# An expert layer's v × (tanh + 1): one vector operation in place of two pool operations, and the second product four places behind

## The edit

The two GpSimd operations and their buffer tmp_s go. Right behind v, in the same place, VectorE computes (tanh + 1) × v in place, and signals the same event as the second GpSimd operation did. The W2 product of a chunk stands four places behind the chunk's first product, where it stood six behind.

```diff
-W2_LAG = 6
+W2_LAG = 4
...
-            def swiglu(it, m):
-
-                need(pool, it, "E", "vv", m)
-                if m:
-                    need(pool, it, "E", "gg", m - 1)
-                done("E", "gs", pool.tensor_tensor(tmp_s[:], act_t[:, m % 2, :], vg[:, m % 2, :], ALU.mult))
-                need(pool, it, "E", "gs", m)
-                done("E", "gg", pool.tensor_tensor(vg[:, m % 2, :], tmp_s[:], vg[:, m % 2, :], ALU.add))
-
             def step(it):
                 for p in range(PLACES):
                     if runs("B", it) and 5 <= p < 8 * NP + 5:
                         norm(it, p - 5)
-                    if runs("E", it):
-                        for m in range(NM):
-                            if p == chunk_place(m) + 3:
-                                swiglu(it, m)
...
+            def e_silu(it, m):
+
+                need(dve, it, "E", "vv", m)
+                done("E", "gg", dve.scalar_tensor_tensor(
+                    out=vg[:, m % 2, :], in0=act_t[:, m % 2, :], scalar=1.0, in1=vg[:, m % 2, :],
+                    op0=ALU.add, op1=ALU.mult))
...
                             if p == chunk_place(m) + 2:
                                 e_product(it, m)
+                                e_silu(it, m)
```

More of the change, by code:

```diff
@@ L255, in program @@
         tmp_u = sb("tmp_u", [P, S])
-        tmp_s = sb("tmp_s", [P, S])
         vg = sb("vg", [P, 2, S])
@@ L335, in program @@
                      vlc=1, vlg=1, aex=1, vgt=1, agh=1, vgl=1, chain=N_CHAIN["D"]),
-            E=events("E", xin=1, aG=NE, at=NM, vu=NM, vv=NM, gs=NM, gg=NM, pw2=NM, vmod=1, ays=1, vx=1),
+            E=events("E", xin=1, aG=NE, at=NM, vu=NM, vv=NM, gg=NM, pw2=NM, vmod=1, ays=1, vx=1),
             F=events("F", vz=1, ah=2, vhl=1, aV=4, vV=4, chain=N_CHAIN["F"]),
```

## What the kernel has to compute

```python
h1 = _lora_in(xf, W1, b1, A1, B1)
h3 = _lora_in(xf, W3, b3, A3, B3)
g = jax.nn.silu(h1) * h3
y_e = _lora_out(g, W2, b2, A2, B2)
y = jnp.einsum('te,ted->td', gates, y_e)
```

## Where the time went without the edit

| | before |
|---|---|
| median time, 3 runs | 1774.9 us |
| span of the profiled execution | 1774.5 us |
| TensorE matmul busy | 1507.8 us (85%) |
| VectorE busy | 1139.1 us (64%) |
| ScalarE busy | 848.7 us (48%) |
| GpSimd busy | 688.8 us (39%) |
| chain that ended last, by engine | PE 64%, DVE 18%, ACT 8%, issue 7%, POOL 1% |

### One profiled run, no edit

How to read it: one execution, slowest core, us unless ns; L and a number is a source line. 1 busy time by engine, 2 the same in 40 slices (tenths; PEclk the granted TensorE clock), 3 DMA queues, 4 the chain that set the end, 5 groups by cost and what they waited for, 6 DMA issues and landing times.

```text
span 1774.5 us, 25319 instructions
## 1 busy us (share of the span) xinstructions
PE 1507.8 (85%) x6961; PEld 977.4 (55%) x6961; DVE 1139.1 (64%) x2853; ACT 848.7 (48%) x1990; POOL 688.8 (39%) x781
## 2 busy tenths in 40 slices
PE   5997669898899979997899979997889988997885
PEld 3663345664556555664556555664556555655552
DVE  4235666676668576685768586685758585657553
ACT  1102236564456545564456545564556454645561
POOL 1003514561445334461445334552346344632240
PEclk9859979999899989999899989998999989998998
DMA  4130000000000000000000000000000000000000
GB/s 141 28 95 6 1 6 1 1 1 7 1 1 7 2 8 1 1 7 8 1 1 7 2 8 1 7 1 8 1 1 7 1 1 1 7 1 1 1 7 6
DMA packets 20474, 17.49 MB, mean 10 GB/s; under 512 B 5893, under 2 KB 16602, under 8 KB 20186
## 3 DMA queue, kind: packets, MB, share of 16 engines
q1 hardware_dynamic: 20314, 15.59, 3.0%
HBM read 13.49 MB, written 2.10 MB: 9 GB/s over the span
## 4 chain that ended last, share of the span: by engine, by line
PE 64%; DVE 18%; ACT 8%; issue 7%; POOL 1%; DVEq 1%; DMA 1%; SPq 0%; ACTq 0%; POOLq 0%
PE psum L1409 10%; PE psum L1393 9%; PE psum L1338 5%; PE psum L1283 5%; PE psum L1284 4%; PE psum L1285 4%; PE psum L1386 3%; PE psum L1436 3%; PE psum L1384 3%; PE psum L1421 3%; DVE ql L1039 3%; PE psum L1313 2%; PE psum L1314 2%; DVE negmax L1055 2%; ACT arena L716 2%
## 5 line engine op out<-in xcount | busy, mean ns | idle before, releaser
L581 POOL TENSOR_TENSOR arena<-arena,rden 128x512 f32<-128x512 f32 (+3 forms) x512 | 361.7, 731 | 570.8 <-DVE rden L1062 570.8
L1055 DVE TENSOR_REDUCE negmax<-psum 128x1 f32<-128x512 f32 (+3 forms) x512 | 250.2, 489 | 241.8 <-PE psum L1386 223.5
L716 ACT ACTIVATE arena<-psum,negmax 128x512 f32<-128x512 f32 (+3 forms) x512 | 268.9, 525 | 203.0 <-DVE negmax L1055 165.6
L590 POOL TENSOR_TENSOR tmp_s<-act_t,vg 128x512 f32<-128x512 f32 x128 | 164.6, 1286 | 459.9 <-DVE vg L988 459.6
L1393 PE MATMUL psum<-ident,arena 128*128 128x128 f32 x1280 | 247.9, 293 | 60.6 <-DVE ql L1039 59.5
L1384 PE MATMUL psum<-khl,qh 128*128 128x512 f32 (+3 forms) x512 | 219.7, 429 | 71.2 <-ACT arena L716 51.5
L1393 PEld LDWEIGHTS psum<-ident,arena 128*128 128x128 f32 x1280 | 154.1, 144 | 211.1 <-issue 110.5
L724 ACT ACTIVATE arena<-psum 128x512 f32<-128x512 f32 (+1 forms) x256 | 126.1, 493 | 198.7 <-PE psum L1393 196.8
L1409 PE MATMUL psum<-arena 128*64 128x128 f32 (+3 forms) x1024 | 195.3, 459 | 22.4 <-ACT arena L724 7.8
L1386 PE MATMUL psum<-khl,ql 128*128 128x512 f32 (+3 forms) x512 | 191.6, 374 | 0.0
L1384 PEld LDWEIGHTS psum<-khl,qh 128*128 128x128 f32 x512 | 100.5, 196 | 144.7 <-ACT arena L716 77.7
(11 more groups left out here) (235 smaller groups left out, 2721.0 us busy)
## 6 DMA issues: line engine op xcount, KB each, us to landing
x<-in_L_attn_input_seq SPq DMA_DIRECT2D x8, 256.0 KB, 2.8
arena<-in_L_ffn_w_out SPq DMA_DIRECT2D x2, 1024.0 KB, 5.5
out_x<-arena SPq DMA_DIRECT2D x8, 256.0 KB, 2.3
arena<-in_L_attn_qkv_w SPq DMA_DIRECT2D x1, 1536.0 KB, 8.0
arena<-in_L_ffn_W SPq DMA_DIRECT2D x1, 1024.0 KB, 5.9
wo<-in_L_attn_out_w SPq DMA_DIRECT2D x1, 512.0 KB, 9.8
act_t<-in_L_wmod SPq DMA_DIRECT2D x1, 384.0 KB
vg<-in_L_wmod SPq DMA_DIRECT2D x1, 384.0 KB
```

The source lines that it names most:

```text
L581: done("B", "gP", pool.tensor_tensor(p, p, rden[:, n // 8 % 2, n % 8:n % 8 + 1].broadcast_to([P, (q + 1) * P]), ALU.mult))
L590: done("E", "gs", pool.tensor_tensor(tmp_s[:], act_t[:, m % 2, :], vg[:, m % 2, :], ALU.mult))
L716: done("B", "aex", act.activation(prob[:, h, P_AT[q]:P_AT[q] + (q + 1) * P], src[:, 0:(q + 1) * P], ACT.Exp, bias=negmax[:, n // 8 % 2, n ...
L1055: done("B", "vnm", dve.reduce_max(negmax[:, n // 8 % 2, n % 8:n % 8 + 1], src[:, 0:(q + 1) * P], AX_X, negate=True))
```

## Forecast, written ahead of the run

TensorE was taken to bound most of an iteration, VectorE the part with the layer norms. Plus 22 us (added operation), minus 32 (VectorE waits), minus 5 (TensorE stalls and clock): about 15 us less, 1760 us, range 1732 to 1795.

## On the chip

The kernel now needs 3.6% more time.

The changed kernel takes 1843.4 us (median of 4 runs, 1839.1 to 1846.6) against 1778.1 us for the kernel before (median of 4: the three runs named ahead and one of 1784.0): a ratio of 1.0358, 95% interval 1.0328 to 1.0388. It is slower by 3.6%, and outside the range given.

The account below looks back on a forecast made before the run.

Parts of the forecast that it names:

- The removed GpSimd work frees VectorE: Around each iteration's first chunks, VectorE's exposed waits for GpSimd go: 4 us per iteration, 32 us over eight.
- The price of the added operation: One more VectorE operation per chunk, 88 us in all, a quarter of it exposed: plus 22 us.
- The net of the two: Whole kernel: plus 22 us for the added operation, minus 32 and minus 5 us given back, about 15 us less.
- the lost slack: At four places W2 has less slack behind a late VectorE; set off against its 11.1 us lost to GpSimd.
- which I take as even: W2 product on TensorE: most of its 11.1 us loss to GpSimd goes, less slack at four places offsets it.
- The clock: TensorE stalls less and falls less in clock: a few us, entered as minus 5 us.
- The way to the other side: Half of 88 us exposed, W2 waiting, only 15 us given back: about 1805 us; slower by over 0.5%: chance 0.25.
- the delayed row maximum: VectorE is in order, so each added operation delays the next row maximum, exp, score bank and transposes; towards 1805 us.

## Review

### Why the prediction was wrong

The main cause: the W2 product was moved from six to four places behind its chunk, and its new places in TensorE's order cost 3.75%, about 64 us. Two kernels that differ only in that, and in which W2 reads a constant and waits for nothing, took 1826.9 and 1763.0 us. The vector operation, with W2 left six places behind, made the kernel 1% faster: 1763.0 us, 0.9898 of the time before.

- **The removed GpSimd work frees VectorE: right.** Vector operations that wait while a GpSimd operation runs were to give back 4 us in each iteration, some 32 us, and a few more through TensorE. With no multiplication on any engine the kernel took 0.9759 of the time, 43 us less, and VectorE was busy 1070.7 us where it was 1139.1. In the five long iterations in the middle of each profile (some 200 us each, 992.9 us together before) that gave back 22.9 us, 4.6 us each; 19.2 us more came back ahead of them, where the W2 product had waited 11.1 us for GpSimd. A copy of 128x512 at an iteration's start went from 1.40 to 0.43 us. The Trainium skill, "SBUF — State Buffer", section "Who interferes with whom", says that VectorE and GpSimd share a pair of SBUF ports under an exclusive lock, and that a vector instruction with two SBUF inputs contends with a GpSimd instruction that reads SBUF. The trace agrees: a two-input operation of the LSTM fell from a mean of 990 ns to 699 ns.
- **The price of the added operation: near, and somewhat short.** It was put at 22 us, a quarter of 128 times 0.684 us, or 2.75 us for an iteration. It measured 25 us by the ratio (1.0142) between the kernel without the multiplication and the one with it on VectorE, both with W2 six places behind, and 29 us by their medians. In the long iterations it was 4.6 us each. Its busy time was 97.1 us, since it too is slower beside the divisions that stay on GpSimd: the 28 that ran beside one took 0.99 to 1.00 us, the other 100 took 0.69.
- **The net of the two: the number came out, in part by luck.** Minus 15 us was forecast; minus 18 us was measured (1763.0 against 1780.5 us in that comparison). But it was forecast as some 2 us less in each iteration, and the five long iterations took 993.1 us with the exchange and 992.9 us before. Of the 13.1 us between the two profiles, 9.8 us lie ahead of them. There stood all of the 11.1 us that W2 had waited for GpSimd, which the prediction set off against the lost slack.
- **The move of W2, "which I take as even": wrong, and the step that failed.** It cost 4.65%, 80 us. It was weighed only as slack against a late VectorE. That part, the wait, is 15 us: 1.0358 with it, 1.0271 without. Almost all of it stands in the first 255 us (20.8 of the 21.8 us of waits). The other part was not looked at: what a moved product leaves and what it meets. Six places behind, each W2 product stood in a place without an h1 or h3, and some of them ran in time in which TensorE had only a wait for ql before it (the low part of the projected queries, which VectorE makes). Four behind, TensorE stood idle for 3.80 us at such a spot where it stood idle for 2.20 us with the product six behind, and did the product later, ahead of an h1 on which ScalarE and VectorE wait. Without any wait for its values, the move cost 10 us in each of the five long iterations (1040.4 against 990.0 us). The gain of 3.25 us of the iteration's start was gone by place 27, and at place 63 the iteration was 8.26 us behind.
- **The clock.** The prediction expected a TensorE that stalls less and falls less in clock. With W2 left six places behind there was a little of that: 261.7 us idle for 266.7, and a mean granted clock of 0.931 to 0.945 in the runs for 0.925 to 0.937. The moved product did the opposite. Behind the 3.80 us wait the granted clock was 0.52 over 5 us, against 1.00 over 3 us at the same spot with the product six places behind, and products of 512 columns took 0.63 us for 0.39, the 1.2 and the 2.4 GHz level. Between the two kernels without the wait, the mean granted clock was 0.933 and 0.942, some 40 us more at the lower level, which accounts directly for at most 20 of the 60 us of span; the profile counts 8.0 us more busy time for the same products and 52.1 us more idle time. The Trainium skill, "TensorE: Matmul & The Clock Gate", section "HAM oscillation", has idle gaps between bursts of products lower the clock. The trace agrees at this spot: the clock was 1.00 up to 878.0 us and 0.64 in the next 2 us, in the middle of the gap. That the missing product decided it is not shown. In the kernel before, with the product in the same gap and 2.25 us of wait, the clock behind it was 0.54. And the clock is the smaller part: 5.9 of the 10.0 us that an iteration loses by the move without a wait lie where the granted clock is lower by 0.01 at most. In a stretch of some 50 us at 1.00 in both, the same 196 products took 2.61 us longer.
- **The way to the other side.** 1805 us was named for it, with half of the added operation exposed and W2 waiting for it. The direction came true, the reason in the main did not: the delayed row maximum, told as its main part, can be no more than the operation's own 25 to 29 us, and with that the kernel was still faster than before; the time was 1843.4 us.

How much of the 64 us comes from the emptied places and how much from the products now ahead of an h1 or h3 wasn't tried apart, and stays open. Five places behind, where half of the products stand in a place without h1 and h3 and half ahead of an h1, took 1.0077 of the time before, 1.8% more than six, with no lower granted clock (0.935 to 0.947). In the five long iterations that was 22.7 us where four places cost 44.5 us. So the loss goes with the number of products in filled places, but this run doesn't split the two either.

### What to carry to other kernels

In a pipeline where each engine has one fixed order, moving an operation on the bounding engine is a change of its own, even when its data are ready: look at which idle time it filled where it stood, and what waits behind it where it goes. Test a move and an exchange of engines apart. An operation taken from GpSimd can give VectorE back as much as it costs there: in the long iterations of this kernel the two were equal. And ask in which part of the program a gain lies: here the start had most of it, not the steady state.

### What the runs showed that was not expected

- The same gap in the same place can have another clock behind it: with the W2 product in it the wait was 2.20 us and the granted clock 1.00 in one kernel, 2.25 us and 0.54 in another; without the product it was 3.80 us and 0.52.
- A data wait of TensorE can be nearly harmless while the position of the waiting product is not: without the wait the kernel four places behind was still 2.7% slower than the one before. In the five long iterations the wait cost nothing (1037.6 us with it, 1040.4 without).
- Another order of the same products costs time even at the full clock: 2.61 us in a stretch of some 50 us, with TensorE idle for 6.77 us where it was idle for 4.39.
- Taking 329 us of GpSimd work off made VectorE's unchanged operations 68.4 us shorter (1139.1 to 1070.7 us), a fifth of the GpSimd time taken off.
- Four places behind with the multiplication left on GpSimd cost 12.4%: 168.9 us of waits ahead of W2 where there were 11.1 us.
